# Local attention layers: the place of the MLP's norm in VectorE's and TensorE's order, and unread matmuls ahead of the first MLP

## The edit

On VectorE `norm_out` (the MLP norm's last part) goes from part 2 of step 8 to part 0, ahead of the copy of the transposed probabilities and of the reciprocal. On TensorE `turn_h` (the transpose of the normed rows) goes from part 0 of step 9 to part 2 of step 8. And in steps 5 and 6 of the first slot TensorE does 8, 4 and 8 matmuls of 128x128 whose result nobody reads.

```diff
+    UNREAD = {(5, 1): 8, (5, 2): 4, (6, 0): 8}
+
+    def unread(self, nc, pe, before, s, part):
+        n = self.UNREAD.get((s, part), 0)
+        if n > 0:
+            pe.wait_ge(before.x_added, B)
+        for _ in range(n):
+            nc.tensor.matmul(self.net.ps[:, self.MLP, S:S + P], self.net.ident[:], self.net.ident[:], start=True, stop=True)
...
     def pe(...):
         def between(s, part):
-            self.run(s, part, ((7, 0, project_out), (-5, 2, turn_z), (7, 2, shift_rows), (-4, 2, lambda i: project_qk(i, 1)), (9, 0, turn_h),
+            self.run(s, part, ((7, 0, project_out), (-5, 2, turn_z), (7, 2, shift_rows), (-4, 2, lambda i: project_qk(i, 1)), (8, 2, turn_h),
                                (9, 1, hidden), (10, 0, project_mlp), (-4, 0, lambda i: project_qk(i, 0)),
                                (-2, 1, project_v), (-2, 2, lambda i: turn_qk(i, 0)), (-1, 0, lambda i: turn_qk(i, 1))))
+            if part != 1:
+                self.unread(nc, pe, before, s, part)
 
         def before_scores(s):
+            self.unread(nc, pe, before, s - 1, 1)
...
     def dve(...):
         def between(s, part):
-            self.run(s, part, (... (7, 2, norm_in), (-4, 0, lambda i: times_cos(i, 0)), (8, 2, norm_out),
+            self.run(s, part, (... (7, 2, norm_in), (-4, 0, lambda i: times_cos(i, 0)), (8, 0, norm_out),
```

More of the change, by code:

```diff
@@ L983, in between @@
         def between(s, part):
-            self.run(s, part, ((-5, 2, columns), (7, 0, add_output), (-1, 0, lambda i: copy_k(i, 1)), (7, 2, norm_in), (-4, 0, lambda i: times_cos(i, 0)), (8, 2, norm_out),
+            self.run(s, part, ((-5, 2, columns), (7, 0, add_output), (-1, 0, lambda i: copy_k(i, 1)), (7, 2, norm_in), (-4, 0, lambda i: times_cos(i, 0)), (8, 0, norm_out),
                                (-4, 2, lambda i: times_cos(i, 1)),
```

## What the kernel has to compute

```python
def _layer(x, wqkv, qs, ksc, wo, lg, lb, w1, b1, w2, b2):
    h = shift_token(x)                      # second half of the features from the token before
    q, k, v = jnp.split(h @ wqkv, 3, axis=-1)
    ...
    q, k = rotary_xpos(l2norm(q) * qs, l2norm(k) * ksc)
    o = local_attention(q, k, v)
    x = x + o @ wo
    h = shift_token(x)
    h = (h - mu) / jnp.sqrt(var + 1e-05) * lg + lb
    h = h @ w1 + b1
    a, g = jnp.split(h, 2, axis=-1)
    h = a * jax.nn.gelu(g, approximate=False)
    return x + h @ w2 + b2
```

## The kernel as it stood

| what | before |
|---|---|
| time, median of 3 runs | 983.1 us (982.81 to 984.33) |
| profiled execution: its own time | 983.89 us |
| profiled execution: its span | 982.1 us |
| mean granted TensorE clock (share of full) | 0.957 |
| TensorE matmul busy | 881.2 us, 90% |
| VectorE busy | 660.1 us, 67% |
| ScalarE busy | 572.9 us, 58% |
| GpSimd busy | 351.1 us, 36% |

### Profiler output for the unedited kernel

The page is one execution under the profiler, slowest core; times in us unless marked ns, Lnnn a source line. Parts: engine busy times, 40 slices in busy tenths (PEclk is TensorE's granted clock), DMA queues, the critical chain, the costliest instruction groups (busy, mean ns, idle before and its releaser), DMA issues. The chain is left out here.

```text
span 982.1 us, 20346 instructions
## 1 busy us (share of the span) xinstructions
PE 881.2 (90%) x6439; PEld 665.0 (68%) x6439; DVE 660.1 (67%) x2542; ACT 572.9 (58%) x1603; POOL 351.1 (36%) x517
## 2 busy tenths in 40 slices
PE   6999998877988888899999999999988997889796
PEld 4777775545655556667777777777757984658566
DVE  5566567767889889567577667657743568687732
ACT  4877776664766666656565656656642522372334
POOL 1333336654455543222333243252322720010035
PEclk9999999899998899999999999999987999899988
DMA  9991000000000000000000007000005833000002
GB/s 308 138 209 49 1 2 1 1 23 1 1 1 1 2 1 2 1 1 26 2 2 2 1 12 277 2 13 1 2 12 162 252 89 164 1 1 4 1 24 41
DMA packets 40414, 44.97 MB, mean 46 GB/s; under 512 B 4726, under 2 KB 33964, under 8 KB 39542
## 3 DMA queue, kind: packets, MB, share of 16 engines
q1 hardware_dynamic: 37270, 39.49, 15.1%
q0 software_dynamic: 3040, 4.19, 1.7%
HBM read 34.12 MB, written 10.31 MB: 45 GB/s over the span
## 5 line engine op out<-in xcount | busy, mean ns | idle before, releaser
L321 POOL TENSOR_SCALAR arena<-arena,recip 128x256 f32<-128x256 f32 (+3 forms) x384 | 199.6, 531 | 414.2 <-DVE recip L284 413.6
L256 ACT ACTIVATE arena<-arena,negmax 128x256 f32<-128x256 f32 (+3 forms) x384 | 208.4, 544 | 73.1 <-DVE negmax L301 72.7
L213 PE MATMUL ps<-ident,arena 128*128 128x128 f32 x960 | 153.1, 280 | 10.1 <-POOL arena L321 9.0
L213 PEld LDWEIGHTS ps<-ident,arena 128*128 128x128 f32 x960 | 112.9, 143 | 62.1 <-issue 42.8
L301 DVE CUSTOM_DVE_ANT_0 arena<-ps,kmask_all 128x512 f32<-128x512 f32 x128 | 87.2, 690 | 75.5 <-PE ps L201 74.0
L201 PE MATMUL ps<-arena 64*128 64x256 f32 (+2 forms) x768 | 98.8, 376 | 4.3 <-DVE negmax L301 3.6
L225 PE MATMUL ps<-arena 128*64 128x128 f32 (+1 forms) x1280 | 97.9, 291 | 0.0
L225 PEld LDWEIGHTS ps<-arena 128*64 128x64 f32 x1280 | 70.1, 136 | 30.2 <-issue 24.1
L276 DVE COPY arena<-ps 128x512 f32<-128x512 f32 (+1 forms) x128 | 83.4, 651 | 2.4 <-PE ps L213 2.3
L301 DVE CUSTOM_DVE_ANT_0 arena<-ps,mask 128x256 f32<-128x256 f32 x128 | 48.7, 421 | 49.8 <-PE ps L201 28.3
L265 ACT COPY arena<-ps 128x128 f32<-128x128 f32 (+1 forms) x96 | 28.6, 298 | 85.1 <-PE ps L225 84.8
(11 more groups left out here) (396 smaller groups left out, 1787.9 us busy)
## 6 DMA issues: line engine op xcount, KB each, us to landing
arena<-in_fc SPq DMA_DIRECT2D x23, 256.0 KB, 2.8
slot_table<-blank SPq DMA_DIRECT2D x1, 4716.0 KB, 37.0
experts<-in_fc SPq DMA_DIRECT2D x1, 2304.0 KB, 11.1
experts<-in_proj SPq DMA_DIRECT2D x1, 2304.0 KB, 15.5
experts<-in_inter SPq DMA_DIRECT2D x1, 2048.0 KB, 8.9
experts<-in_output SPq DMA_DIRECT2D x1, 2048.0 KB, 12.5
arena<-in_L_ffn_wqkv SPq DMA_DIRECT2D x2, 768.0 KB
arena<-slot_table SPq DMA_DIRECT2D x23, 65.5 KB, 2.4
```

The lines of the kernel that those rows point to most:

```text
L213: last = nc.tensor.transpose(net.ps[:, self.turn_bank + u % 2, dst:dst + P], net.probs[:, u % 4, src:src + P], net.ident[:])
L256: nc.scalar.activation(x, x, ACT.Exp, bias=net.negmax[:, u % 4, i:i + 1], scale=-1.0, accum_out=net.sums[:, u % 4, i:i + 1]).then_inc(self ...
L321: nc.gpsimd.tensor_scalar(x, x, net.recip[:, u % 4, i:i + 1], 1.0, ALU.mult, ALU.mult).then_inc(self.normed, 1)
```

## On the chip

The kernel now needs 1.0% less time.

| | before | after |
|---|---|---|
| time, median | 982.95 us (980.15 to 984.33, 4 runs) | 972.28 us (971.42 to 973.61, 4 runs) |
| ratio after / before | | 0.9896, 95% interval 0.9871 to 0.9921 |
| profiled execution: time, span | 983.89 us, 982.1 us | 971.42 us, 969.6 us |
| mean granted TensorE clock | 0.957 | 0.974 |
| VectorE busy | 660.1 us | 646.1 us |

The change took 10.7 us off, 1.0%; in a second session it took 14.2 us off by the medians (969.67 against 983.89 us; ratio 0.9868, interval 0.9846 to 0.9890).

What follows compares the result with a forecast made beforehand. TensorE was taken to be full in the local layers except where the MLP's norm stands in its way. Sum: 983.1 - 11 (five slots) - 1 (clock) = 971 us; predicted 971.0 us, range 964.0 to 978.0.

Steps and rivals of the forecast that it cites:

- only the five slots that meet a later slot's rotary products gain, 2.2 us each: Local layers' MLP norm: about 2.2 us stay saved in each of five slots overlapping GpSimd's rotary products, 11 us.
- GpSimd's chain starts later and becomes the limit: Local-layer slots: a normalisation and GpSimd's addition start about 2.3 us later; second sine product and next normalisations become the limit.
- VectorE does the norm while GpSimd, its sine product done, waits for the reciprocal: Local-layer slots: the norm runs nearly undisturbed in GpSimd's wait; hidden matmuls start some 2.3 us earlier.
- the strongest way to the other side, GpSimd's chain ending 0.8 us later and 987 us: Five slots: late chain holds back probabilities and TensorE, clock saves nothing, 983.1 + 4 = 987 us; slower given 0.07.
- the hidden matmuls run partly at a better clock: Local layers' MLP: hidden matmuls start some 2.3 us earlier, partly at a better clock; no separate size given.
- eight unread matmuls take 1.1 us: TensorE's waits, one 2.18 us long: eight 128x128 matmuls take about 1.1 us, so they should fit.
- if the clock stays up, that gives 1.6 us, at two chances in three: Four 128x512 matmuls behind the filled waits: 1.94 instead of 3.50 us, saving 1.6 us; two chances in three, counted 1 us.
- the last three slots give nothing: Local layers' three last slots: no gain from the moved norm.

## Looking back

### Why the prediction of 971 us came true

The change was made of two things: VectorE's MLP norm was moved ahead of the copy and the reciprocal of the attention, and 20 matmuls that nobody reads were put into TensorE's waits ahead of the first MLP. The forecast was 971 us; measured were 972.3 us against 983.0, and 969.7 against 983.9 in a second session. A slot is one batch of one local layer; its landmark is its first shift matmul on TensorE, and the hidden matmuls are the first product of its MLP.

**The main cause: VectorE's norm and GpSimd's rotary addition no longer run side by side.** In the kernel before, the norm's first scaling started 0.09 us after GpSimd's addition and took 2.32 us; afterwards it took 0.32. With the norm alone moved, five slots took 142.08 us instead of 152.69, 10.6 us less, and the time fell from 983.7 to 968.8 us on one chip and from 983.9 to 971.5 on another. The counter-proof left every order as it was and only made GpSimd's addition wait for the norm: the scalings took 0.3 us each, the five slots 136.97 us, and the time fell to 966.8 us. It is the collision that cost time, not the norm's place in the order. In the counter-proof the second slot's hidden matmuls started 2.5 us earlier than in the kernel before, and the slot was 3.1 us shorter; the other 0.6 us arose behind their start, where they took 2.86 us instead of 4.66. What the clock alone was worth in it was not separated.

**Step: only the five slots that meet a later slot's rotary products gain, 2.2 us each.** Right: 2.1 us each, 10.6 us against the 11 forecast. The transpose's wait fell from 3.60 to 0.64 us. Measured from the slot's landmark, the hidden matmuls started 10.04 us after it instead of 12.03: 2.0 us earlier, where 2.3 were expected.

**Step: GpSimd's chain starts later and becomes the limit.** Right. Its addition started 9.56 us after the landmark instead of 7.01, a delay of 2.55 us where 2.3 had been expected. TensorE then waited 0.85 and 1.18 us for it, and the transposes at the end of that chain started 18.25 us after the landmark instead of 20.33: 2.08 us earlier, and the second slot became 2.03 us shorter. With half of GpSimd's second addition left out, the slots became another 1.0 us shorter each (137.11 us for five) and the kernel took 964.8 us, where the moved norm alone took 968.8 on the same chip.

**Step: VectorE does the norm while GpSimd, its sine product done, waits for the reciprocal.** Right. The sine product ended at 264.23 us, the scalings ran from 264.48 us on in 0.32 and 0.34 us, and GpSimd stood still for 2.52 us until 266.75. One small product inside the norm came too early for that gap; it lay beside the sine product and took 1.20 us.

**Step: the strongest way to the other side, GpSimd's chain ending 0.8 us later and 987 us.** It did not come. Counted from the landmark, the second slot's last normalisation of the chain ended at 18.95 us instead of 19.77, so 0.8 us earlier, though the chain had started later.

**Step: the hidden matmuls run partly at a better clock.** They did, but it gave nothing. They took 4.54 to 5.07 us in the five slots of the kernel before, and 2.75 or 2.76 us in four of the five after. In the changed kernel the first slot's hidden matmuls still took 4.44 us, and the windows show a granted clock of 0.58; in the second they took 2.76 us at 1.00. Both slots lasted 28.4 us. At full clock TensorE reached the next transposes 1.7 us sooner and waited there for GpSimd: 2.03 us in two waits (0.85 and 1.18) where the slower slot had one of 0.41. The windows are those of the changed kernel (stretch in us, its length, busy time of TensorE, its loads, VectorE, ScalarE and GpSimd, granted clock, DMA share, GB/s):

```profile
240.00:244.00 4.00, 4.00 (x13) 2.68 (x13) 3.97 (x13) 3.71 (x11) 4.00 (x4) 0.58 0.02 4
268.00:272.00 4.00, 4.00 (x30) 2.92 (x28) 3.97 (x13) 3.97 (x12) 4.00 (x3) 1.00 0.00 0
```

The first slot's rows of TensorE's timeline in the changed kernel:

```profile
239.56 4.44 PE L779 MATMUL ps<-arena 128*128 128x256 f32 x12
...
247.77 0.55 PE L213 MATMUL ps<-ident,arena 128*128 128x128 f32 x3 [0.41 <-POOL arena L321]
```

In the kernel before, the first slot's hidden matmuls and the transposes at the end of the second slot's stretch:

```profile
245.64 4.54 PE L767 MATMUL ps<-arena 128*128 128x256 f32 x12 [0.39 <-ACT arena L834]
...
284.31 0.49 PE L213 MATMUL ps<-ident,arena 128*128 128x128 f32 x3
```

**Step: eight unread matmuls take 1.1 us.** Mis-sized: they took 2.05 us, since each makes two records (16 in all), while a transpose of that size makes one: eight transposes take 1.07 us, close to the 1.1 that was forecast for the matmuls. They still fitted: the wait of 2.18 us in front of the scores shrank to 0.20, and the scores were not late.

**Step: if the clock stays up, that gives 1.6 us, at two chances in three.** The mechanism held in all four profiled executions that have the unread matmuls: the projection behind them took 1.88 us, against 3.24 to 3.55 in the four without them. The stretch shrank by 1.62 us. In time, the unread matmuls alone gave 2.55 us (interval 0.4 to 4.1) over the kernel before; on top of the moved norm they gave 1.85 us in medians, which the spread of the runs does not confirm.

**Step: the last three slots give nothing.** The sixth gave back 1.11 us in the first profiled execution of the change. Its hidden matmuls took 4.01 us at the lower clock. In another execution of the same kernel the lower clock (0.60 over the 4 us ahead) fell on the matmuls ahead of them; the hidden matmuls took 2.76 us, and the slot 22.87 us against 22.86 before the change. So the loss does not come in every execution. Whether the change has a part in it stays open: in the eight profiled executions the slot took 22.87, 23.97 and three times 23.56 us with the norm moved, and 22.85, 22.86 and 24.20 us with the norm where it was.

**How good the agreement is.** Part of it is luck. The two first profiled executions also differ by 2.4 us ahead of any changed instruction, where one projection took 3.50 us in one and 1.88 in the other. The path behind the attention layers, which no kernel here changes, was measured from the first weight load for the shared expert's output to the end of the span: 245.1 us before (737.0 to 982.1), 245.4 in one execution of the change (724.2 to 969.6), 240.2 in another (723.7 to 963.9). The forecast sum (12 us) agrees with what the traces assign to the change (10.6 + 1.6 = 12.2 us); that the time moved by 10.7 us in one session and by 14.2 in another is of the size of that scatter. Which part of it is the chip's was not tested. The slots themselves do not scatter: five took 142.08 to 142.11 us in all four profiled executions with the norm moved and GpSimd's work whole.

### What to carry to other kernels

Where two engines slow each other, look at what each could do in the other's gap: 1.26 us of waiting put into GpSimd saved about 3.1 us in each of five slots, and needed no reordering. A piece moved ahead of another engine's input delays that engine; follow its whole chain to the end of the stage, since that is where the gain will be cut off. And before a faster clock is counted as a gain, look at who is waited for right behind.

### What the runs showed of the hardware

GpSimd's two-input operations slow some operations of VectorE and leave others alone. All these are of the second slot of the kernel before, in its timeline (L963 scaling, L966 an addition, L890 a small product, L870 and L877 GpSimd):

```profile
267.78 2.51 POOL L870 TENSOR_TENSOR experts<-arena,sin_t 128x512 f32<-128x512 f32 x2 [0.95 <-ACT arena L813]
...
269.41 0.90 DVE L890 SCALAR_TENSOR_TENSOR nwt<-seed 128x2 f32<-128x2 f32 x1
...
270.99 2.36 POOL L877 TENSOR_TENSOR arena<-arena,experts 128x1024 f32<-128x1024 f32 x1
...
273.30 2.50 POOL L870 TENSOR_TENSOR experts<-arena,sin_t 128x512 f32<-128x512 f32 x2
273.32 0.33 DVE L963 TENSOR_SCALAR arena<-ps,mv,rstd 128x64 f32<-128x64 f32 x1
273.58 1.04 DVE L963 TENSOR_SCALAR arena<-z_padded,mv,rstd 128x64 f32<-128x64 f32 x1
...
274.90 1.17 DVE L966 TENSOR_TENSOR z_padded<-z_padded,rows 128x256 f32<-128x256 f32 x1
```

The scaling whose source lies in PSUM takes 0.33 us even beside GpSimd; the one with its source in SBUF takes 1.04 and 2.32 us, against 0.32 when GpSimd rests, and the addition of two SBUF tiles 1.17 against 0.43. The price is no fixed factor: it is about what is left of GpSimd's operation when VectorE's starts. The scaling of 2.32 us ended at 273.40 us and the addition beside it at 273.35; the small product of 0.90 us (0.20 in the changed kernel) ended at 270.31 and the sine product at 270.29. The moved norm did not escape wholly: in the changed kernel the next small product (L906) took 1.20 us and ended at 264.25, the sine product at 264.23. Before, it had taken 0.31 beside a normalisation, but then the product ahead of it had taken 0.90 instead of 0.20, so this part cost about the same either way.

In these rows GpSimd began first, and VectorE alone paid: GpSimd's addition took 2.36 us beside the norm and 2.37 with the norm moved. Where GpSimd's addition was held back it started 0.14 us after VectorE's addition of two SBUF tiles (268.61 against 268.47 us), and there it was the one to lose: it took 2.52 us, and 2.51 or 2.52 in each of the five slots, while VectorE's took 0.42 us, as it does alone. So among the operations that collide here, the one that came second waited for the first. The Trainium skill, "GPSIMD Engine Reference", section "Specifications", says that GpSimd shares its SBUF interfaces with VectorE and contends with VectorE's instructions that run in a 2-port performance mode or have two SBUF inputs. The durations above agree for the operations with two SBUF inputs; in which mode the scaling ran no run shows.

The lower clock does not come at the same place in every execution. The value projection near 194 us, ahead of any change, took 1.88 us in two of eight profiled executions and 3.12 to 3.62 in the other six.
